# A graph network on one core: first node stage turned by a transpose and scaled by GpSimd, z of every fourth chunk kept in SBUF

## The chip, the core and the metric

The kernel runs on one core of a Trainium2 chip. The metric is the device time of one execution in microseconds; the median of three runs of the kernel before is 3446.47 us (3439.77 to 3447.5). In the text PE is TensorE, PEld its weight loads, DVE VectorE, ACT ScalarE, POOL GpSimd and SP the engine that issues most DMAs.

## What is computed

50,000 nodes with 128 features each and 50,000 edges go through a graph convolution and then through two layers of message passing, with a normalisation of each row after both parts. All arithmetic is float32. Cut to what matters:

```python
h = X * norm_src
agg = segment_sum(h[src], dst, num_segments=N) * norm_dst
gX = relu(agg @ W) + relu(X @ Wres)
out = gamma * (gX - mean(gX, axis=0)) * rsqrt(var(gX, axis=0) + eps) + beta
x = layernorm(x + out)                       # rows; this is z of the first node stage

h = x @ W_enc.T + b_enc
for l in range(2):
    m = relu(concat([h[row], h[col]]) @ msg_W1[l].T + msg_b1[l]) @ msg_W2[l].T + msg_b2[l]
    agg = segment_sum(m, col)
    h = layer_norm(h + concat([h, agg]) @ upd_W[l].T + upd_b[l]) * ln_g[l] + ln_b[l]
return layernorm(x + h @ W_out.T + b_out)
```

## The kernel before

The work is written stage after stage, with a barrier between: ranking of the edges, placing, planning, then `edges` and `conv` (the convolution, whose result g lies with features on partitions), the first node stage `nodes` (layer -1), and for each of the two layers an edge stage (`edges0`, `edges1`) and a node stage (`nodes0`, `nodes1`). Every node stage is `node_stage` with another `layer`; its flags are `conv` for the first and `final` for the last.

A node stage goes over 98 chunks of 512 nodes. A chunk is a tile of 128 partitions by 512 columns, handled as four blocks of 128 (J = 4), and is 256 KB. Tiles have rings of four buffers, so buffer b holds chunks b, b+4 and so on; PSUM tiles have two. Each engine runs its own list of steps, with a lag for each: in step s it does part A of chunk s-1, part B of chunk s-4 and so on. `pipelined` writes the list as a loop over four steps, `straight` writes every step out. Engines wait for each other by semaphores that count chunks.

In the first node stage, SP loads g (`in_a`, from `table_g`) and x (`in_x`), issues the stores of z and p, and issues load after store in one fixed order (`load` of chunk c, then `store` of chunk c-7). Of every fourth chunk (b == HELD, which is 0: 25 of the 98) g is not loaded, since it was left in the SBUF tile `held`. POOL adds the bias to `in_x` (`add_bias`, L1281). PE turns and scales g with one matmul against a diagonal matrix (`flip`, L1371), DVE adds it to x (`make_y`, L1443), takes the moments of each row (`statistics` L1454, `moments` L1460), inverts the root that ACT took (`invert` L1464), and makes the shift of the normalisation (`offset_y`, L1470), an operation on 128x4 elements with two inputs in SBUF. ACT normalises (`norm_y`, L1318) and copies z after PE has turned it (`flip_z` L1390, `copy_z` L1336). PE multiplies the turned z with two weights (`project`, L1406 and L1407), DVE takes p (`evacuate_p`, L1484) and ACT takes q (`evacuate_q`, L1342). What orders DVE's work in the steady state is this line, per chunk twelve instructions:

```python
pipelined(dve, [(make_y, 1), (stats_y, 1), (moments_y, 1), (evacuate_p, 5), (invert_y, 2), (offset_y, 2)])
```

In `nodes0` and `nodes1` PE has `update` (L1381, L1382), `flip_z` and `project`, and z of the stage before comes back from DRAM as `in_z`. POOL makes a tile `extra` in two operations (L1286, L1289). In `nodes1` the first z is loaded once more (`load_x1`, L1261, into `in_x`) and turned inside `project` (L1403) ahead of the product (L1404), DVE makes v (`make_v`, L1449), ACT writes its normalised form to `res` (`norm_v`, L1327), and SP stores `res` as the result (L1266), eleven steps behind the load.

Of the kernel before, what the change touches and what calls it, by code (L numbers as in the profile page):

```python
# [8 lines left out]
P = 128  # L9
N, E, D, L = 50000, 50000, 128, 2  # L10
J = 4
CH = P * J
# [1194 lines left out]
def node_stage(nc, m, x, out, layer):  # L1207
# [3 lines left out]
    with ExitStack() as ctx:  # L1211
# [9 lines left out]
        if conv:  # L1221
            in_x, coef, spread, diag, bias = sb("in_x"), one("coef", 8), one("spread", P), one("diag", P), one("bias", D)
        else:
            in_z, extra = sb("in_z"), sb("extra")
        if final:
            in_x, v, res, ps_x = sb("in_x"), sb("v"), sb("res"), pbank("ps_x", 2)
# [12 lines left out]
        with nc.Block() as block:  # L1239

            @block.sync
            def _(sp):
# [3 lines left out]
                def load(c, b, turn):  # L1246
# [8 lines left out]
                    else:  # L1255
                        sp.dma_start(in_z[:, b, :], m.table_z[layer][bass.ds(c * P, P), :]).then_inc(s_z[b], 16)

                def load_x1(c, b, turn):
                    if reused(c, RING):
# [13 lines left out]
                for b in range(RING):  # L1273
                    for k in ("r",) if final else ("z", "p"):
# [3 lines left out]
            def _(pool):  # L1278
# [19 lines left out]
            def _(act):  # L1298
# [23 lines left out]
                def norm_v(c, b, turn):  # L1322
                    act.wait_ge(s_rstd2, c + 1)
                    if reused(c, RING):
                        act.wait_ge(s_store["r"][b], turn * 16)
                    for j in range(J):
                        nc.scalar.activation(res[:, b, j * D:(j + 1) * D], v[:, b, j * D:(j + 1) * D], ACT.Copy,  # L1327
                                             scale=rstd2[:, b % 2, j, :]).then_inc(s_res, 1)

                def copy_z(c, b, turn):  # L1330
                    act.wait_ge(s_flip_z, c + 1)
                    if reused(c, RING):
# [3 lines left out]
                    nc.scalar.copy(z_t[:, b, :], ps_t[:, b % 2, :]).then_inc(s_z_t, 1)  # L1336
# [20 lines left out]
            def _(pe):  # L1357
                part = lambda t, b, j: t[:, b, j * P:(j + 1) * P]
                if conv:
# [4 lines left out]
                def flip(c, b, turn):  # L1364
                    if b != HELD:
                        pe.wait_ge(s_a[b], turn * 16 + 16)
                    if reused(c, 2):
                        pe.wait_ge(s_y, c - 1)
                    for j in range(J):
                        g = m.held[:, turn * CH + j * P:turn * CH + (j + 1) * P] if b == HELD else part(in_a, b, j)  # L1370
                        last = nc.tensor.matmul(part(ps_y, b % 2, j), g, diag[:], start=True, stop=True)  # L1371
                    last.then_inc(s_sum, 1)

                def update(c, b, turn):
                    pe.wait_ge(s_a[b], turn * 16 + 16)
                    pe.wait_ge(s_z[b], turn * 16 + 16)
                    if reused(c, 2):
                        pe.wait_ge(s_y, c - 1)
                    for j in range(J):
                        to = part(ps_y, b % 2, j)  # L1380
                        nc.tensor.matmul(to, part(in_a, b, j), m.uw[:, layer, :], start=True, stop=False)  # L1381
                        last = nc.tensor.matmul(to, part(in_z, b, j), m.wproj[:, layer, 2 * D:3 * D], start=False, stop=True)  # L1382
# [10 lines left out]
                def project(c, b, turn):  # L1393
                    pe.wait_ge(s_z_t, c + 1)
                    if final:
# [5 lines left out]
                    for j in range(J):  # L1401
                        if final:
                            nc.tensor.transpose(part(ps_q, b % 2, j), part(in_x, b, j), m.ident[:])  # L1403
                            last = nc.tensor.matmul(part(ps_q, b % 2, j), part(z_t, b, j), m.wout[:], start=False, stop=True, skip_group_check=True)  # L1404
                        else:
                            nc.tensor.matmul(part(ps_q, b % 2, j), part(z_t, b, j), m.wproj[:, nxt, D:2 * D], start=True, stop=True)  # L1406
                            last = nc.tensor.matmul(part(ps_p, b % 2, j), part(z_t, b, j), m.wproj[:, nxt, 0:D], start=True, stop=True)  # L1407
# [3 lines left out]
                elif final:  # L1411
                    pipelined(pe, [(flip_z, 5), (update, 1), (project, 6)])
                else:
                    pipelined(pe, [(flip_z, 4), (update, 1), (project, 5)])

            @block.vector
            def _(dve):
                if conv:
# [14 lines left out]
                    nc.vector.tensor_scalar(diag[:], m.ident[:], coef[:, 3:4], None, ALU.mult)  # L1433
# [120 lines left out]
```

## Time and profile before

| What | Before |
|---|---|
| Median of three runs | 3446.47 us |
| The profiled execution's own time | 3446.32 us |
| Its span, first to last instruction | 3444.6 us |
| PE busy | 86% of the span |
| DVE, ACT, POOL busy | 78%, 69%, 54% |
| Mean granted TensorE clock | 0.971 of full speed |
| Moved by DMA | 777.79 MB, mean 226 GB/s |

The profile has been taken from one execution. The span and the times inside it are those of that execution, 1.7 us under its own time. The busy share of an engine is a mean over stages with quite different limits, so the stages are read apart: the first node stage lies between about 1225 and 1565 us of the span, `nodes0` between about 2110 and 2515 us, and `nodes1` from about 3077 us to the end. A view by windows gives the busy time of each engine in a stretch, a view by lines the durations of one kind of instruction, and a timeline what stood ahead of an instruction and who released it.

### The profile page before, as it was taken

To read this page: it belongs to the slowest core of one execution; us is meant where nothing else is said; L and a number is where in the kernel's file an instruction comes from. 1 tells how busy PE (TensorE), PEld (TensorE's weight loads), DVE (VectorE), ACT (ScalarE), POOL (GpSimd) and SP (SyncE) were. 2 spreads that over 40 slices of the span, in tenths; PEclk is the share of its full clock that TensorE was granted. 3 is DMA by queue.
4 is the path that set the end of the run, shared out by engine and by line. 5 is a ranking of instruction groups with operands and counts; after the bars stand their busy time and mean duration, and the time that the engine had idled before them with its cause. 6 is when DMAs were issued, how large, how long until landed. Compare 5 with 4: busy or idle time off the path is not lost. (4 is left out here: it accounts for less than half of the span.)

```text
span 3444.6 us, 92529 instructions
## 1 busy us (share of the span) xinstructions
PE 2975.2 (86%) x25312; PEld 2674.1 (78%) x25312; DVE 2700.0 (78%) x8634; ACT 2379.7 (69%) x5642; POOL 1846.0 (54%) x1782
## 2 busy tenths in 40 slices
PE   4975656777767789997999998999979999989998
PEld 3753334555543378987999998999979999989998
DVE  9999967888856688885777776666657777769998
ACT  3779945777742368886777775666657777759999
POOL 0000036577755533335776776555547767766664
PEclk9999988999979989999999999999989999999999
DMA  0027635777649989997776654999977766548887
GB/s 21 2 69 229 223 103 162 221 219 215 195 139 340 346 280 355 366 356 250 225 221 208 191 158 123 327 327 326 328 239 229 221 210 194 164 129 287 296 295 240
DMA packets 460711, 777.79 MB, mean 226 GB/s; under 512 B 113689, under 2 KB 115865, under 8 KB 460393
## 3 DMA queue, kind: packets, MB, share of 16 engines
q1 hardware_dynamic: 355046, 548.85, 48.2%
q10 hardware_dynamic: 67714, 147.73, 12.5%
q0 software_dynamic: 37632, 77.15, 9.2%
q8 instruction: 178, 2.92, 0.3%
q14 instruction: 141, 1.15, 0.1%
HBM read 451.50 MB, written 321.78 MB: 224 GB/s over the span
## 5 line engine op out<-in xcount | busy, mean ns | idle before, releaser
L883 DVE SCALAR_TENSOR_TENSOR edges_acc<-edges_acc,keep,edges_ps_a 128x128 f32 (+1 forms) x2352 | 820.3, 349 | 272.1 <-issue 145.9
L851 POOL DMA_INDIRECT ring<-table_p,esrc x784 | 787.5, 1004 | 313.3 <-issue 206.0
L1011 PE MATMUL edges_ps_m<-ring,ident 128*128 x3136 | 609.7, 276 | 33.8 <-POOLq L840 33.8
L1012 PE MATMUL edges_ps_m<-edges_q_ring,edges_turned 128*128 x3136 | 608.8, 276 | 0.0
L1011 PEld LDWEIGHTS edges_ps_m<-ring,ident 128*128 128x128 f32 x3136 | 478.6, 193 | 34.7 <-ACT edges_turned L967 17.7
L1012 PEld LDWEIGHTS edges_ps_m<-edges_q_ring,edges_turned 128*128 128x128 f32 x3136 | 478.8, 193 | 0.0
L979 ACT ACTIVATE edges_msg<-edges_ps_m 128x512 f32<-128x512 f32 x392 | 234.2, 597 | 295.5 <-PE edges_ps_m L1012 294.7
L1021 PE MATMUL edges_ps_a<-edges_onehot,edges_msg 128*128 128x128 f32 x3136 | 414.0, 275 | 0.0
L851 POOL DMA_INDIRECT ring<-table_h,esrc x344 | 327.7, 953 | 138.5 <-issue 93.5
L1021 PEld LDWEIGHTS edges_ps_a<-edges_onehot,edges_msg 128*128 128x128 f32 x3136 | 381.7, 192 | 0.0
L868 DVE TENSOR_TENSOR edges_onehot<-iota,drel 128x512 f32<-128x512 f16 x441 | 305.0, 692 | 96.1 <-PE edges_ps_a L1021 94.0
L1286 POOL TENSOR_TENSOR nodes_extra<-ub,deg 128x512 f32<-128x512 f32 x196 | 203.8, 1040 | 285.8 <-DVE nodes_y L1443 244.9
L1036 PEld LDWEIGHTS edges_ps_a<-ring,edges_onehot 128*128 128x128 f32 x1568 | 195.5, 196 | 175.9 <-issue 104.1
L1381 PE MATMUL nodes_ps_y<-uw,nodes_in_a 128*128 128x128 f32 x1568 | 306.0, 277 | 19.4 <-DMA nodes_in_z<-table_z 19.4
L1382 PE MATMUL nodes_ps_y<-wproj,nodes_in_z 128*128 128x128 f32 x1568 | 305.5, 277 | 0.0
L1407 PE MATMUL nodes_ps_p<-wproj,nodes_z_t 128*128 128x128 f32 x1568 | 303.2, 275 | 0.0
L1406 PE MATMUL nodes_ps_q<-wproj,nodes_z_t 128*128 128x128 f32 x1568 | 303.1, 275 | 0.0
L1036 PE MATMUL edges_ps_a<-ring,edges_onehot 128*128 x1568 | 224.0, 287 | 90.8 <-DVE edges_acc L883 47.5
L965 ACT ACTIVATE edges_turned<-edges_d_ring,minus_lane 128x512 f32<-128x512 f16 x392 | 279.3, 712 | 21.8 <-DMA edges_d_ring<-table_d 21.6
L967 ACT ACTIVATE edges_turned<-edges_turned,one 128x512 f32<-128x512 f32 x392 | 283.1, 722 | 12.8
L1454 DVE BATCH_NORM_STATS2 nodes_st<-nodes_y 128x6 f32<-128x128 f32 x1176 | 255.6, 280 | 6.9
L1289 POOL TENSOR_TENSOR nodes_extra<-nodes_extra,bu 128x512 f32<-128x512 f32 x196 | 249.8, 1274 | 15.4
(315 smaller groups left out, 6776.2 us busy)
## 6 DMA issues: line engine op xcount, KB each, us to landing
table_z<-nodes_z_t SPq DMA_DIRECT2D x196, 256.0 KB, 5.0
table_p<-nodes_p_out SPq DMA_DIRECT2D x196, 256.0 KB
table_q<-nodes_q_out ACTq DMA_DIRECT2D x196, 256.0 KB
edges_q_ring<-table_q SPq DMA_DIRECT2D x196, 256.0 KB, 4.8
edges_d_ring<-table_d ACTq DMA_DIRECT2D x98, 512.0 KB
table_t<-edges_acc SPq DMA_DIRECT2D x196, 256.0 KB
nodes_in_a<-table_t SPq DMA_DIRECT2D x196, 256.0 KB
nodes_in_z<-table_z SPq DMA_DIRECT2D x196, 256.0 KB, 4.3
```

The costliest lines, as they stand in the source:

```text
L851: nc.gpsimd.indirect_dma_start(out=ring[:, e % RE * W:e % RE * W + P], out_offset=None, in_=table[:, :], in_offset=bass.IndirectOffsetOnAx ...
L868: nc.vector.tensor_tensor(onehot[:, i % HR, :, :], m.iota[:, 0:P].unsqueeze(1).to_broadcast([P, 4, P]), m.drel[:, 4 * i:4 * i + 4].unsquee ...
L883: nc.vector.scalar_tensor_tensor(out=to, in0=to, scalar=m.keep[:, s:s + 1], in1=ps_a[:, i % AR, where(j):where(j) + F], op0=ALU.mult, op1= ...
L967: nc.scalar.activation(to, to, ACT.Relu, bias=m.one[:], scale=-1.0).then_inc(s_turned, 1)
L1011: nc.tensor.matmul(to, m.ident[:], rows[j], start=True, stop=False)
L1012: last = nc.tensor.matmul(to, turned[:, i % QR, j * P:(j + 1) * P], slots[j], start=False, stop=True)
L1021: last = nc.tensor.matmul(ps_a[:, i % QR, j * P:(j + 1) * P], msg[:, i % QR, j * P:(j + 1) * P], onehot[:, i % HR, j, :], start=True, stop ...
L1036: last = nc.tensor.matmul(ps_a[:, i % AR, where(j):where(j) + F], onehot[:, i % HR, j, :], rows[j], start=True, stop=True)
L1381: nc.tensor.matmul(to, part(in_a, b, j), m.uw[:, layer, :], start=True, stop=False)
L1382: last = nc.tensor.matmul(to, part(in_z, b, j), m.wproj[:, layer, 2 * D:3 * D], start=False, stop=True)
L1406: nc.tensor.matmul(part(ps_q, b % 2, j), part(z_t, b, j), m.wproj[:, nxt, D:2 * D], start=True, stop=True)
L1407: last = nc.tensor.matmul(part(ps_p, b % 2, j), part(z_t, b, j), m.wproj[:, nxt, 0:D], start=True, stop=True)
```

## The change

In the first node stage `flip` becomes a transpose of g against the identity, so the diagonal matrix and the DVE instruction that makes it go. The scaling of g is now a GpSimd multiplication of the whole chunk in place, `scale_g`, with the column `coef[:, 3:4]` spread over the 512 columns; it waits for g's load (none for a held chunk) and PE's `flip` waits for it. In POOL's list it stands ahead of `add_bias`. `copy_z` of a held chunk writes to `held` in place of `z_t`, its z is not stored, and `held` lives through both layers: `update` of `nodes0` and the turn inside `project` of `nodes1` read the held chunks from it, and their loads go. In `nodes1` the tile `res` goes: `norm_v` writes over v, v is stored, and `make_v` waits for the store of four chunks before to have landed, where it waited for `norm_v` of that chunk. PE's lists of `nodes0` and `nodes1` are written out instead of looped.

```diff
@@ SP
                     else:
-                        sp.dma_start(in_z[:, b, :], m.table_z[layer][bass.ds(c * P, P), :]).then_inc(s_z[b], 16)
+                        if not (layer == 0 and b == HELD):
+                            sp.dma_start(in_z[:, b, :], m.table_z[layer][bass.ds(c * P, P), :]).then_inc(s_z[b], 16)
                 def load_x1(c, b, turn):
+                    if b == HELD:
+                        return
                     if reused(c, RING):
                         sp.wait_ge(s_proj, c - (RING - 1))
...
-                        sp.dma_start(chunk_rows(out, c), res[0:parts(c), b, :]).then_inc(s_store["r"][b], 16)
+                        sp.dma_start(chunk_rows(out, c), v[0:parts(c), b, :]).then_inc(s_store["r"][b], 16)
                         return
-                    sp.wait_ge(s_z_t, c + 1)
-                    sp.dma_start(m.table_z[nxt][bass.ds(c * P, P), :], z_t[:, b, :]).then_inc(s_store["z"][b], 16)
+                    if not (conv and b == HELD):
+                        sp.wait_ge(s_z_t, c + 1)
+                        sp.dma_start(m.table_z[nxt][bass.ds(c * P, P), :], z_t[:, b, :]).then_inc(s_store["z"][b], 16)
@@ POOL
+                def scale_g(c, b, turn):
+                    g = held(m, turn) if b == HELD else in_a[:, b, :]
+                    if b != HELD:
+                        pool.wait_ge(s_a[b], turn * 16 + 16)
+                    nc.gpsimd.tensor_tensor(g, g, coef[:, 3:4].to_broadcast([P, CH]), ALU.mult).then_inc(s_scaled, 1)
+
                 if conv:
                     pool.wait_ge(s_bias, 2)
-                    pipelined(pool, [(add_bias, 0)])
+                    pipelined(pool, [(scale_g, 0), (add_bias, 0)])
@@ ACT
                 def norm_v(c, b, turn):
                     act.wait_ge(s_rstd2, c + 1)
-                    if reused(c, RING):
-                        act.wait_ge(s_store["r"][b], turn * 16)
                     for j in range(J):
-                        nc.scalar.activation(res[:, b, j * D:(j + 1) * D], v[:, b, j * D:(j + 1) * D], ACT.Copy,
+                        nc.scalar.activation(v[:, b, j * D:(j + 1) * D], v[:, b, j * D:(j + 1) * D], ACT.Copy,
                                              scale=rstd2[:, b % 2, j, :]).then_inc(s_res, 1)
...
-                    nc.scalar.copy(z_t[:, b, :], ps_t[:, b % 2, :]).then_inc(s_z_t, 1)
+                    nc.scalar.copy(held(m, turn) if conv and b == HELD else z_t[:, b, :], ps_t[:, b % 2, :]).then_inc(s_z_t, 1)
@@ PE
                 def flip(c, b, turn):
-                    if b != HELD:
-                        pe.wait_ge(s_a[b], turn * 16 + 16)
+                    pe.wait_ge(s_scaled, c + 1)
                     if reused(c, 2):
                         pe.wait_ge(s_y, c - 1)
                     for j in range(J):
-                        g = m.held[:, turn * CH + j * P:turn * CH + (j + 1) * P] if b == HELD else part(in_a, b, j)
-                        last = nc.tensor.matmul(part(ps_y, b % 2, j), g, diag[:], start=True, stop=True)
+                        g = kept(turn, j) if b == HELD else part(in_a, b, j)
+                        last = nc.tensor.transpose(part(ps_y, b % 2, j), g, m.ident[:])
...
-                    pipelined(pe, [(flip_z, 5), (update, 1), (project, 6)])
+                    straight([(flip_z, 5), (update, 1), (project, 6)], 0, NC + 6)
                 else:
-                    pipelined(pe, [(flip_z, 4), (update, 1), (project, 5)])
+                    straight([(flip_z, 4), (update, 1), (project, 5)], 0, NC + 5)
@@ DVE
-                    nc.vector.tensor_scalar(diag[:], m.ident[:], coef[:, 3:4], None, ALU.mult)
...
                     dve.wait_ge(s_proj, c + 1)
                     if reused(c, RING):
-                        dve.wait_ge(s_res, c * J - J * (RING - 1))
+                        dve.wait_ge(s_store["r"][b], turn * 16)
```

How POOL's instructions stand in the loop of the first node stage, four chunks to a turn (`held` is the held g, then its z; `nodes_coef` the column of scales), before as - and in the change as +:

```order
-L1281 TENSOR_TENSOR nodes_in_x<-nodes_in_x,nodes_bias 128x512 x4
+L1299 TENSOR_TENSOR held<-held,nodes_coef 128x512
...
+L1285 TENSOR_TENSOR nodes_in_x<-nodes_in_x,nodes_bias 128x512
+L1299 TENSOR_TENSOR nodes_in_a<-nodes_in_a,nodes_coef 128x512
+L1285 TENSOR_TENSOR nodes_in_x<-nodes_in_x,nodes_bias 128x512
+L1299 TENSOR_TENSOR nodes_in_a<-nodes_in_a,nodes_coef 128x512
+L1285 TENSOR_TENSOR nodes_in_x<-nodes_in_x,nodes_bias 128x512
+L1299 TENSOR_TENSOR nodes_in_a<-nodes_in_a,nodes_coef 128x512
+L1285 TENSOR_TENSOR nodes_in_x<-nodes_in_x,nodes_bias 128x512
```

Each addition now stands behind a multiplication of the same chunk, and a multiplication of a held chunk stands right behind the addition of the chunk before.

SP's queue in the loop of `nodes1`, a turn of which is four steps; two steps of before:

```order
L1250 DMA nodes_in_a<-table_t 128x512
L1256 DMA nodes_in_z<-table_z 128x512
...
L1261 DMA nodes_in_x<-table_z 128x512
...
L1266 DMA out<-nodes_res 128x512
...
L1250 DMA nodes_in_a<-table_t 128x512
L1256 DMA nodes_in_z<-table_z 128x512
...
L1261 DMA nodes_in_x<-table_z 128x512
...
L1266 DMA out<-nodes_res 128x512
```

And the first two steps of the turn in the change, where the first has no `load_x1`:

```order
L1250 DMA nodes_in_a<-table_t 128x512
L1257 DMA nodes_in_z<-table_z 128x512
...
L1269 DMA out<-nodes_v 128x512
...
L1250 DMA nodes_in_a<-table_t 128x512
L1257 DMA nodes_in_z<-table_z 128x512
...
L1264 DMA nodes_in_x<-table_z 128x512
...
L1269 DMA out<-nodes_v 128x512
```

The store of v stays where the store of `res` stood, behind the load of x, which is absent in one step of four.

## Rows read from the trace of the kernel before

**Rows 1.** the page, its first line

```profile
span 3444.6 us, 92529 instructions
```

**Rows 2.** busy us by windows (x instructions): PE, PEld, DVE, ACT, POOL; PEclk; DMA share; GB/s

```profile
1300.00:1400.00 100.00, 93.52 (x802) 89.64 (x802) 87.49 (x347) 84.30 (x202) 36.64 (x30) 1.00 1.01 358
...
1400.00:1500.00 100.00, 94.14 (x811) 90.78 (x811) 86.03 (x344) 84.64 (x203) 35.99 (x29) 1.00 1.01 361
...
2200.00:2300.00 100.00, 100.00 (x900) 100.00 (x899) 65.36 (x275) 63.65 (x176) 57.65 (x51) 1.00 0.98 328
...
3200.00:3300.00 100.00, 100.00 (x903) 100.00 (x902) 98.36 (x564) 95.16 (x311) 65.28 (x58) 1.00 0.90 295
```

**Rows 3.** timeline of the first node stage, DVE and POOL: start us, us, engine, line

```profile
1380.30 0.68 DVE L1443 TENSOR_TENSOR nodes_y<-nodes_ps_y,nodes_in_x 128x512 f32<-128x512 f32 x1
...
1383.20 0.16 DVE L1470 SCALAR_TENSOR_TENSOR nodes_shift<-nodes_mv,nodes_rstd 128x4 f32<-128x4 f32 x1
...
1383.47 0.69 DVE L1443 TENSOR_TENSOR nodes_y<-nodes_ps_y,nodes_in_x 128x512 f32<-128x512 f32 x1
...
1386.23 1.27 POOL L1281 TENSOR_TENSOR nodes_in_x<-nodes_in_x,nodes_bias 128x512 f32<-128x512 f32 x1 [1.24 <-DMA nodes_in_x<-in_x]
...
1386.39 1.13 DVE L1470 SCALAR_TENSOR_TENSOR nodes_shift<-nodes_mv,nodes_rstd 128x4 f32<-128x4 f32 x1
...
1387.44 0.68 DVE L1443 TENSOR_TENSOR nodes_y<-nodes_ps_y,nodes_in_x 128x512 f32<-128x512 f32 x1
```

**Rows 4.** groups of instructions by line: count, busy us, mean ns, idle before

```profile
L1470 DVE SCALAR_TENSOR_TENSOR nodes_shift<-nodes_mv,nodes_rstd 128x4 f32<-128x4 f32 x98 | 44.8, 457 | 11.3 <-DVE nodes_rstd L1464 0.2
...
L1281 POOL TENSOR_TENSOR nodes_in_x<-nodes_in_x,nodes_bias 128x512 f32<-128x512 f32 x98 | 124.6, 1273 | 220.9 <-DMA nodes_in_x<-in_x 206.4 <-DVE nodes_bias L1436 14.4
...
L1153 POOL TENSOR_TENSOR conv_agg<-conv_sum_a,norm 128x512 f32<-128x512 f32 x98 | 100.9, 1039 | 106.7 <-DMA conv_sum_a<-table_s 83.3 <-PE conv_ps_a L1196 23.4
...
L1371 PE MATMUL nodes_ps_y<-nodes_diag,nodes_in_a 128*128 128x128 f32 x584 | 78.2, 278 | 0.0
...
L1390 PE MATMUL nodes_ps_t<-ident,nodes_z 128*128 128x128 f32 x1176 | 181.0, 277 | 26.4 <-ACT nodes_z L1318 23.0 <-ACT nodes_z L1320 2.6
```

**Rows 5.** waits between 1300 and 1500 us: us in total, times, longest

```profile
POOL nodes_in_x L1281 <- DMA nodes_in_x<-in_x: 127.4, 58, 3.9
...
DVE nodes_y L1443 <- issue: 5.5, 11, 0.5
```

**Rows 6.** timeline of the first node stage, SP's DMA issues and POOL

```profile
1400.57 0.35 SPq L1271 DMA_DIRECT2D table_p<-nodes_p_out  x1
...
1401.20 0.35 SPq L1250 DMA_DIRECT2D nodes_in_a<-table_g  x1
...
1401.74 0.61 SPq L1254 DMA_DIRECT2D nodes_in_x<-in_x  x1
...
1407.48 1.27 POOL L1281 TENSOR_TENSOR nodes_in_x<-nodes_in_x,nodes_bias 128x512 f32<-128x512 f32 x1 [3.10 <-DMA nodes_in_x<-in_x]
```

**Rows 7.** timeline of the first node stage, its first additions on POOL

```profile
1225.41 4.96 POOL L1281 TENSOR_TENSOR nodes_in_x<-nodes_in_x,nodes_bias 128x512 f32<-128x512 f32 x4 [14.45 <-DVE nodes_bias L1436]
```

**Rows 8.** timeline of nodes0, PE: two turns of z that follow each other

```profile
2302.81 0.60 PE L1390 MATMUL nodes_ps_t<-ident,nodes_z 128*128 128x128 f32 x4
...
2306.82 0.60 PE L1390 MATMUL nodes_ps_t<-ident,nodes_z 128*128 128x128 f32 x4
```

**Rows 9.** timeline of nodes1: SP, ACT, PE, DVE; last a store's median us to landing

```profile
3253.02 0.36 SPq L1266 DMA_DIRECT2D out<-nodes_res  x1
...
3255.51 0.57 ACT L1336 COPY nodes_z_t<-nodes_ps_t 128x512 f32<-128x512 f32 x1
...
3255.59 0.60 PE L1390 MATMUL nodes_ps_t<-ident,nodes_z 128*128 128x128 f32 x4
...
3255.89 0.69 DVE L1449 TENSOR_TENSOR nodes_v<-nodes_ps_q,bout 128x512 f32<-128x512 f32 x1
...
out<-nodes_res SPq DMA_DIRECT2D x97, 256.0 KB, 3.6
```

More of the change, by code:

```diff
@@ L1221, in node_stage @@
         if conv:
-            in_x, coef, spread, diag, bias = sb("in_x"), one("coef", 8), one("spread", P), one("diag", P), one("bias", D)
+            in_x, coef, spread, bias, s_scaled = sb("in_x"), one("coef", 8), one("spread", P), one("bias", D), sem("s_scaled")
         else:
@@ L1225, in node_stage @@
         if final:
-            in_x, v, res, ps_x = sb("in_x"), sb("v"), sb("res"), pbank("ps_x", 2)
+            in_x, v = sb("in_x"), sb("v")
             st2, mv2, rstd2 = small("st2", 6), small("mv2", 2), small("rstd2", 1)
@@ L1273, in _ @@
                 for b in range(RING):
-                    for k in ("r",) if final else ("z", "p"):
+                    for k in ("r",) if final else ("p",) if conv and b == HELD else ("z", "p"):
                         sp.wait_ge(s_store[k][b], 16 * slot_uses(RING, b))
@@ L1331, in copy_z @@
                     act.wait_ge(s_flip_z, c + 1)
-                    if reused(c, RING):
+                    if reused(c, RING) and not (conv and b == HELD):
                         act.wait_ge(s_proj, c - (RING - 1))
@@ L1358, in _ @@
                 part = lambda t, b, j: t[:, b, j * P:(j + 1) * P]
+                kept = lambda turn, j: m.held[:, turn * CH + j * P:turn * CH + (j + 1) * P]
                 if conv:
@@ L1375, in update @@
                     pe.wait_ge(s_a[b], turn * 16 + 16)
-                    pe.wait_ge(s_z[b], turn * 16 + 16)
+                    if layer > 0 or b != HELD:
+                        pe.wait_ge(s_z[b], turn * 16 + 16)
                     if reused(c, 2):
@@ L1379, in update @@
                     for j in range(J):
-                        to = part(ps_y, b % 2, j)
+                        to, base = part(ps_y, b % 2, j), kept(turn, j) if layer == 0 and b == HELD else part(in_z, b, j)
                         nc.tensor.matmul(to, part(in_a, b, j), m.uw[:, layer, :], start=True, stop=False)
-                        last = nc.tensor.matmul(to, part(in_z, b, j), m.wproj[:, layer, 2 * D:3 * D], start=False, stop=True)
+                        last = nc.tensor.matmul(to, base, m.wproj[:, layer, 2 * D:3 * D], start=False, stop=True)
                     last.then_inc(s_sum, 1)
@@ L1394, in project @@
                     pe.wait_ge(s_z_t, c + 1)
-                    if final:
+                    if final and b != HELD:
                         pe.wait_ge(s_x[b], turn * 16 + 16)
@@ L1402, in project @@
                         if final:
-                            nc.tensor.transpose(part(ps_q, b % 2, j), part(in_x, b, j), m.ident[:])
+                            nc.tensor.transpose(part(ps_q, b % 2, j), kept(turn, j) if b == HELD else part(in_x, b, j), m.ident[:])
                             last = nc.tensor.matmul(part(ps_q, b % 2, j), part(z_t, b, j), m.wout[:], start=False, stop=True, skip_group_check=True)
                         else:
-                            nc.tensor.matmul(part(ps_q, b % 2, j), part(z_t, b, j), m.wproj[:, nxt, D:2 * D], start=True, stop=True)
-                            last = nc.tensor.matmul(part(ps_p, b % 2, j), part(z_t, b, j), m.wproj[:, nxt, 0:D], start=True, stop=True)
+                            turned = kept(turn, j) if conv and b == HELD else part(z_t, b, j)
+                            nc.tensor.matmul(part(ps_q, b % 2, j), turned, m.wproj[:, nxt, D:2 * D], start=True, stop=True)
+                            last = nc.tensor.matmul(part(ps_p, b % 2, j), turned, m.wproj[:, nxt, 0:D], start=True, stop=True)
                     last.then_inc(s_proj, 1)
@@ L1535, in build @@
             stage("nodes", node_stage, a["x"], out, -1)
-        for l in range(L):
-            stage(f"edges{l}", edge_stage, m.table_p[l], m.table_q[l], m.table_t, False)
-            stage(f"nodes{l}", node_stage, a["x"], out, l)
+            for l in range(L):
+                stage(f"edges{l}", edge_stage, m.table_p[l], m.table_q[l], m.table_t, False)
+                stage(f"nodes{l}", node_stage, a["x"], out, l)
 def kernel(**inputs):
```

## The prediction

> **What bounds the kernel now.** I read the page first for the span [rows 1], then windows inside each node stage, since the change touches only these three, and then waits and timelines of the stage whose windows do not show a full engine.
>
> In `nodes0` and `nodes1` PE is busy for 100 of 100 us at the full granted clock, with 900 and 903 instructions [rows 2], 0.111 us each. PE's transposes of z come 4.01 us apart in `nodes0` [rows 8], and a chunk there has 36 PE instructions (16 + 16 for products, 4 transposes), 36 x 0.111 = 4.0. PE alone sets the pace of both, and no gap is left where its loop turns.
>
> The first node stage has no full engine: PE 94%, DVE 87%, ACT 84% [rows 2]. DVE has twelve instructions per chunk, so 347 and 344 in 100 us are 28.9 and 28.7 chunks, a step of 3.46 to 3.49 us. DVE's own list explains it. From one `make_y` to the next a step takes 3.17 us when the shift (L1470) takes 0.16, and 3.97 when it takes 1.13 [rows 3]. In the long one POOL's addition runs from 1386.23 to 1387.50 and the shift begins inside it, at 1386.39, and ends at 1387.52. The shift works on 128x4 elements, its mean is 457 ns [rows 4], and it is the one DVE operation of the step with two inputs in SBUF: it stands still while POOL works and ends with POOL's instruction. Of its extra 0.97 us the step shows 0.80, so some 0.17 is taken up by pauses that stand there anyway. Beside this DVE pays 5.5 us of "issue" in two hundred [rows 5], 0.095 a chunk, where its loop turns. So a step without POOL would be 3.17 + 0.095 = 3.265.
>
> If the shift falls at any time in the step, an addition of 1.27 us [rows 4] costs on average (1.27 - 0.17)^2 / 2 / T. T = 3.265 + 0.605/T gives T = 3.44, beside the 3.46 to 3.49 found. DVE waits for PE nowhere in this stretch, and POOL's wait for `in_x` (127.4 us [rows 5]) is slack. The DMA engines are at a share of 1.01 with 358 and 361 GB/s [rows 2], so they are close behind, and a rival below rests on that.
>
> **The change part by part.**
>
> *Transpose for the product by the diagonal.* A block of the old flip is two PE instructions (584 for 73 chunks of four blocks), a transpose is one (1176 for 294 chunks) [rows 4]. PE has 24 in place of 28 per chunk, 0.44 us less. DVE does not wait for PE in this stage, so I count nothing; the cover is the DVE step, and without it this would be worth up to 43 us.
>
> *Scaling on POOL.* It adds 98 multiplications of 128x512. The nearest row is L1153, also a product with an operand that repeats one value along the row, 1.04 us; the addition, with an operand that changes along the row, takes 1.27 [rows 4]. I take 1.04 and keep 1.27 as the upper bound. POOL's work per chunk becomes 2.31 us, inside a step of 3.5, so POOL is not the bound. But it is busy for two thirds of the step and the shift meets it more often. The load of g is issued at 1401.20, 0.54 us ahead of x [rows 6], so g lands first, the multiplication starts, and the addition follows at once. Where DVE gets its turn between the two, each costs by its own length: (1.10^2 + 0.87^2)/2 = 0.983, T = 3.265 + 0.983/T = 3.54. Against 3.44 by the same formula that is +0.10 us, over 98 chunks +10.0 us. With 1.27 for the product it is 1.21, T = 3.60 and +16; the lower end is the rival with no meeting at all, -18.
>
> The rows give 1.04 and 1.27 us for two kinds of second operand. The Trainium skill ("GPSIMD Engine Reference", Elementwise — side-by-side cycle accounting) has one price for any operation with two inputs, about 2.6 cycles per element, which would be an estimated 1.11 us and make the term +12; no row of this case has the new product itself, and the sum goes by 1.04.
>
> *The new wait of PE's flip.* x issued at 1401.74 is taken up at 1407.48 [rows 6], 5.74 us later, when landed and no earlier. If g takes as long it lands near 1406.9, is scaled by 1408.0, and is turned for a `make_y` that in steps of 3.2 to 3.5 is not due before 1410. Behind flip on PE stand `flip_z` and `project`, and ACT waits for those; with 0.44 us freed on PE I count 0. At the start the bias frees POOL at 1225.41 and four additions follow each other in 4.96 us [rows 7]; with four products between them this is 9.2, about the pace at which DVE uses them, and I add 0.3 for the first.
>
> *Stores and loads that go.* 25 stores of z, 25 loads in `nodes0`, 25 in `nodes1`, 256 KB each. In the layer stages the cover is PE at 100%: 0. In the first node stage a chunk moves 4.5 tiles in place of 4.75, 5% less, hidden behind DVE: 0 here, and a rival.
>
> *PE's lists written out.* A pace of 4.01 us is what the instructions need [rows 8], so no turn of a loop costs anything: 0. The first node stage is already written out on PE and no wait for PE's own code stands there.
>
> *v stored in place of `res`.* `make_v` now needs a store to have landed. A store issued at 3253.02 takes a median of 3.6 us, so lands at 3256.6; the `make_v` that will need it starts at 3255.89 now, 0.3 us after PE's step began at 3255.59 [rows 9]. So it comes about 0.8 us later. Behind it on DVE stand the statistics, whose root ACT takes before it copies z. That copy runs at 3255.51 to 3256.08, while PE, after four transposes and sixteen products (20 x 0.111 = 2.2 us), needs it at 3257.8: 1.7 us of slack. DVE has 98.4 us of work in a hundred [rows 2], so it keeps up and merely runs later. I count +0.8 once, at the end; the bounds are 0 and, if landing takes over a microsecond more, a rival.
>
> **The sum.** The profiled execution took 3446.32 us, 0.15 us below the median of three runs, its span 3444.6 [rows 1]. 3446.3 + 10.0 + 0.3 + 0.8 = 3457.4, so 3457, slower by 0.3%. A measurement of this kernel can tell some 0.2%, 7 us, from no change; the forecast's own range, 3449 to 3465, touches that.
>
> **The rivals.**
>
> *The shift waits for both POOL operations.* The four additions of the first chunks take 4.96 us, 1.24 each where one alone takes 1.27 [rows 4, 7]: the next begins before the last has ended, and then a waiting shift may find no gap. It then waits out 2.31 us: (2.31 - 0.17)^2/2 = 2.29, T = 3.265 + 2.29/T = 3.86, +0.42 a chunk, +41 us: 3488. It decides when the two come without a pause between, which the 0.54 us between the loads makes common. The Trainium skill ("GPSIMD Engine Reference", Instruction dispatch) has GpSimd's cores begin the next instruction as soon as each has done its share, which speaks for this.
>
> *The DMA queues are the bound, and faster results.* 4.75 tiles of 0.262 MB in 3.46 us are 360 GB/s, just the rate seen at share 1.01 [rows 2]. If that rate sets the pace and the meetings only fill its slack, 4.5 tiles take 3.28 us; loads land sooner, POOL's work moves to a part of the step where no shift is due, and DVE's 3.265 is reached: -18 us, 3429. Against it speaks that no engine but POOL waits for a DMA, and POOL has to fit 2.31 us of work clear of a fixed point in a step of 3.3. The Trainium skill ("HBM Reference", Specifications) gives a core about 358 GB/s of memory bandwidth, and 358 and 361 agree; by that rule the time is this rival's.
>
> *Nothing happens.* The meetings settle so that the sum of both effects is under 7 us: 3446. DVE's phase against the loads is not free, since a later shift delays the next issue of SP, and that can hold the share of shifts that meet POOL where it is.
>
> *The store wait reaches PE.* If v lands over 1 us later than its median in `nodes1`, copies come late and PE stalls; 0.3 us in each of 98 chunks is +29 us: 3476. The windows speak against it, with DMA at 0.90 there and less to move now.
>
> **How the numbers follow.** Forecast 0.40, the double wait 0.15, the DMA bound 0.17, nothing 0.20, the store wait 0.08. Of the forecast's 0.40 a quarter falls within 7 us of no change. Faster by over 0.2%: 0.17 and a little for a mild form of it, 0.21. Within: 0.20 + 0.10 and some, 0.32. Slower: 0.47. The range leaves out the ends of the two outer cases: 3430 to 3484.
>
> **What would show it.** The mean of L1470 above 457 ns and steps of DVE near 3.54 us in the first node stage would show the forecast; shifts of over 1.3 us, longer than any single POOL operation, the double wait; a mean under 300 ns and fewer GB/s, the DMA rival. `nodes0` must keep 4.01 us between transposes and `nodes1` its 903 instructions in 100 us; a stall of PE there, ended by ACT's copy of z, would show the store wait. The forecast is wrong if the first node stage grows shorter, or if the layer stages change by more than 2 us.

## The result and the profile after

| What | Before | After |
|---|---|---|
| Median of eight runs each, same chip | 3441.86 us (3438.08 to 3447.5) | 3453.86 us (3450.46 to 3462.02) |
| Ratio, 95% interval | | 1.0034 [1.0023, 1.0045] |
| The profiled execution's own time | 3446.32 us | 3450.46 us |
| Its span | 3444.6 us | 3448.7 us |

The change costs 12 us, 0.34%. The two profiled executions differ by only 4.1 us: before's lies 4.5 us above its median of eight, after's is the shortest of its eight. So this pair shows where to look, and what each part costs is left to the runs below.

The windows of after, which answer to [rows 2] (columns as there):

```profile
1300.00:1400.00 100.00, 82.52 (x690) 75.66 (x689) 88.68 (x347) 84.98 (x203) 65.27 (x58) 1.00 0.98 338
1400.00:1500.00 100.00, 81.48 (x682) 74.86 (x682) 86.77 (x338) 83.08 (x199) 63.50 (x56) 1.00 0.97 334
2200.00:2300.00 100.00, 100.00 (x900) 100.00 (x899) 65.30 (x275) 63.56 (x175) 57.66 (x51) 1.00 0.93 313
...
3200.00:3300.00 100.00, 99.58 (x895) 99.26 (x894) 97.34 (x559) 94.34 (x308) 64.89 (x56) 1.00 0.85 276
3300.00:3400.00 100.00, 99.57 (x891) 98.81 (x889) 96.76 (x552) 93.72 (x306) 63.97 (x56) 1.00 0.86 273
```

In the first node stage POOL went from 36% to 64%, PE from 94% to 82%, and the transfers from 358 and 361 to 338 and 334 GB/s. `nodes0` kept its 900 PE instructions in 100 us. `nodes1` did not keep its 903: it has 895 and 891, and PE is no longer at 100%. That was foretold as the sign of the rival in which `make_v`'s wait for a store to land, the store wait from here on, reaches PE.

The groups by line in after, beside [rows 4]:

```profile
L1285 POOL TENSOR_TENSOR nodes_in_x<-nodes_in_x,nodes_bias 128x512 f32<-128x512 f32 x98 | 124.9, 1274 | 5.4 <-DMA nodes_in_x<-in_x 5.2
L1299 POOL TENSOR_TENSOR nodes_in_a<-nodes_in_a,nodes_coef 128x512 f32<-128x512 f32 x73 | 76.0, 1041 | 107.7 <-DMA nodes_in_a<-table_g 107.7
L1479 DVE SCALAR_TENSOR_TENSOR nodes_shift<-nodes_mv,nodes_rstd 128x4 f32<-128x4 f32 x98 | 50.0, 510 | 11.3 <-DVE nodes_rstd L1473 0.2
```

The product on POOL takes 1.04 us, as estimated from L1153. The shift rose from 457 to 510 ns. A timeline of after, POOL and DVE, shows how a shift meets the two operations:

```profile
1230.11 1.04 POOL L1299 TENSOR_TENSOR nodes_in_a<-nodes_in_a,nodes_coef 128x512 f32<-128x512 f32 x1
...
1230.25 0.91 DVE L1479 SCALAR_TENSOR_TENSOR nodes_shift<-nodes_mv,nodes_rstd 128x4 f32<-128x4 f32 x1
...
1231.11 1.27 POOL L1285 TENSOR_TENSOR nodes_in_x<-nodes_in_x,nodes_bias 128x512 f32<-128x512 f32 x1
...
1232.34 1.04 POOL L1299 TENSOR_TENSOR held<-held,nodes_coef 128x512 f32 x1
...
1233.30 1.33 DVE L1479 SCALAR_TENSOR_TENSOR nodes_shift<-nodes_mv,nodes_rstd 128x4 f32<-128x4 f32 x1
1233.34 1.26 POOL L1285 TENSOR_TENSOR nodes_in_x<-nodes_in_x,nodes_bias 128x512 f32<-128x512 f32 x1
...
1234.57 1.03 POOL L1299 TENSOR_TENSOR nodes_in_a<-nodes_in_a,nodes_coef 128x512 f32<-128x512 f32 x1
```

The first shift waits out the product until 1231.15 and ends there, though an addition follows at once. The second begins 0.08 us before a product's end, misses the turn there, waits out the addition as well and ends with it at 1234.6, though a product follows at once. As a rule, then, the shift gets its turn between two POOL operations even where these leave no gap, and one that begins in the last tenth of a microsecond of an operation can miss it. The longest of 98 is 1.33 us.

The length of a stage is read from the first and the last start of one instruction of it, `make_y` for the first node stage (L1443 in before, L1452 in after) and the product for `nodes1` (L1404 and L1413), each time before and then after:

```profile
L1443 DVE TENSOR_TENSOR nodes_y<-nodes_ps_y,nodes_in_x x98: 658/691/694, 1227.5 to 1559.7; 128x512 f32<-128x512 f32 x98
...
L1452 DVE TENSOR_TENSOR nodes_y<-nodes_ps_y,nodes_in_x x98: 676/679/693, 1225.8 to 1561.3; 128x512 f32<-128x512 f32 x98
```

```profile
L1404 PE MATMUL nodes_ps_q<-wout,nodes_z_t x784: 275/275/275, 3094.5 to 3436.2; 128*128 128x128 f32 x196
...
L1413 PE MATMUL nodes_ps_q<-wout,nodes_z_t x784: 275/275/275, 3093.9 to 3440.2; 128*128 128x128 f32 x196
```

That is 335.5 us against 332.2 before, and 346.3 against 341.7. In `nodes1` the waits from 3090 to 3440 us name the store (us, times, longest):

```profile
PE nodes_ps_q L1412 <- ACT nodes_z_t L1344: 6.9, 8, 1.5
DVE nodes_v L1458 <- DMA out<-nodes_v: 5.8, 11, 1.1
```

So there are two suspects: POOL's product in the first node stage (+3.3 us in this pair) and the store wait in `nodes1` (+4.6). All the rest is 3.8 us shorter in this pair, and one pair can't tell that from the spread of executions.

### The profile page after: what moved, and what is told of

It reads as the page before. It is cut to its first block and busy times, and to the rows that moved or that the text cites. A ratio compares the mean times of both kernels' runs of the same rounds, so it can differ in the third digit from the quotient of the medians.

```text
span 3448.7 us, 91105 instructions
## 1 busy us (share of the span) xinstructions
PE 2937.4 (85%) x24920; PEld 2624.2 (76%) x24920; DVE 2702.2 (78%) x8633; ACT 2381.1 (69%) x5642; POOL 1951.3 (57%) x1880
## 5 line engine op out<-in xcount | busy, mean ns | idle before, releaser
L1391 PE MATMUL nodes_ps_y<-wproj,nodes_in_z 128*128 128x128 f32 x1368 | 266.7, 277 | 0.0
L1416 PE MATMUL nodes_ps_q<-wproj,nodes_z_t 128*128 128x128 f32 x1368 | 264.5, 275 | 0.0
L1417 PE MATMUL nodes_ps_p<-wproj,nodes_z_t 128*128 128x128 f32 x1368 | 264.5, 275 | 0.0
```

The lines of the kernel that those rows point to most:

```text
L1391: last = nc.tensor.matmul(to, base, m.wproj[:, layer, 2 * D:3 * D], start=False, stop=True)
```

## The experiments

The ratios are to the kernel before, run on the same chip beside them (23 to 35 runs of it, 5 to 12 of each kernel). A tenth of a per cent is 3.4 us. Where two kernels are compared with each other, the microseconds are the difference of their ratios unless medians are named. The lengths of the two stages are those of one profiled execution of each kernel.

| Kernel | Median us | Ratio, interval | First node stage us | `nodes1` us |
|---|---|---|---|---|
| e2_diag | 3446.48 | 1.0012 [1.0003, 1.0020] | 329.6 | 343.8 |
| e1_res | 3446.69 | 1.0017 [1.0008, 1.0026] | 333.1 | 341.7 |
| e3_vstore | 3440.78 | 0.9996 [0.9987, 1.0005] | 324.4 | 342.8 |
| e4_turn | 3449.18 | 1.0021 [1.0013, 1.0030] | 337.2 | 341.6 |
| e7_held | 3443.35 | 0.9999 [0.9990, 1.0008] | 332.4 | 341.7 |
| e5_straight | 3444.71 | 1.0005 [0.9996, 1.0014] | 329.3 | 341.7 |
| e10_v_straight | 3452.37 | 1.0028 [1.0017, 1.0038] | 327.9 | 349.6 |
| e6_noadd | 3431.16 | 0.9965 [0.9953, 0.9977] | 316.1 | 341.7 |
| e8_poolshift | 3442.09 | 1.0000 [0.9991, 1.0009] | 323.0 | 347.3 |
| e9_best | 3431.47 | 0.9965 [0.9951, 0.9978] | 320.0 | 341.7 |
| e11_shift_only | 3435.86 | 0.9979 [0.9970, 0.9987] | 319.8 | 341.7 |

**e2_diag: the old flip in the changed kernel.**

```diff
-                    pe.wait_ge(s_scaled, c + 1)
+                    if b != HELD:
+                        pe.wait_ge(s_a[b], turn * 16 + 16)
...
-                        last = nc.tensor.transpose(part(ps_y, b % 2, j), g, m.ident[:])
+                        last = nc.tensor.matmul(part(ps_y, b % 2, j), g, diag[:], start=True, stop=True)
...
-                    pipelined(pool, [(scale_g, 0), (add_bias, 0)])
+                    pipelined(pool, [(add_bias, 0)])
```

> The changed kernel with the old turn of the first node stage: a product with the diagonal matrix, no scaling on GpSimd; held z, the store of v and PE's written-out lists stay. If the scaling costs what the prediction's formula gave it, the first node stage is back at the length it had before (332 us from first to last make_y) and the time falls by some 10 us against the changed kernel. If the traces so far show the whole of it (335.5 us with the scaling), it falls by 3. If the stage is bound by the DMA queues and the 5% less that it moves now is what counts, the stage comes out below 325 us here, since nothing is added to it, and the time falls by 10 or more. The last stage must keep its 346 us in all cases.

The stage is 329.6 us, not below 325. The time is 0.22% under that of after, 7.6 us: between the two sizes. `nodes1` is 343.8, not 346.

**e1_res: `res` back in the changed kernel.**

```diff
+                    if reused(c, RING):
+                        act.wait_ge(s_store["r"][b], turn * 16)
                     for j in range(J):
-                        nc.scalar.activation(v[:, b, ...
+                        nc.scalar.activation(res[:, b, ...
...
-                        dve.wait_ge(s_store["r"][b], turn * 16)
+                        dve.wait_ge(s_res, c * J - J * (RING - 1))
```

> The changed kernel with res back in nodes1, so that make_v waits for norm_v again and not for a store (to fit it, extra has two buffers there in place of four, and the moments of the convolution lie in a tile that is freed after the first node stage). If the wait for the store is what lengthened nodes1, PE has its 903 instructions in 100 us again, first to last product is 342 us in place of 346, and the time falls by 4 to 5 us. If PE's written-out list is what lengthened it, it stays at 346 and the time with it.

341.7 us, 903 instructions in each hundred, 0.17% or 5.8 us under after: the store wait, and not the list alone, lengthened `nodes1`.

**e3_vstore: only the store of v, in the kernel before** (the same lines the other way round).

> The kernel before with this one part of the change: res goes, v is normalised in place and stored, make_v waits for the store of four chunks before. Nothing else changes. If the wait for the store reaches PE: PE below 900 instructions in 100 us of nodes1, first to last product near 346 us (341.7 before), time up by 4 to 5 us, or a little more, since here all loads of z are still made and landings are later. If not: 342 us and no change.

The second of the two cases: 342.8 us and no change of the time. So the store wait alone is nearly free, as the prediction had it, and in the changed kernel it is not.

**e4_turn: only the transpose and POOL's scaling, in the kernel before** (the lines of e2_diag the other way round).

> The kernel before with this one part of the change: the flip of the first node stage is a transpose and GpSimd scales g; z is still stored and loaded, res is there. Prediction's formula: mean shift up from 457 ns and steps of DVE up by 0.10 us, 10 us in all. As the traces of the changed kernel show it: mean shift 510, +3 us. If the smaller traffic of the changed kernel hid a part of the cost, it is here more than 3, since the stage moves its 4.75 tiles a chunk as before.

+0.21%, 7.2 us; mean shift 520 ns, stage 337.2. The time agrees with the 7.6 of e2_diag. Its interval, 4.5 to 10.3 us, leaves out 3, and 10 lies at its end.

**e7_held: e1_res and e2_diag together**, so that only held z and the written-out lists are left.

> The changed kernel with both costly parts undone: diagonal product in the flip and no scaling, res back in nodes1. What is left of the change is the z of every fourth chunk that stays in SBUF (fewer stores and loads) and PE's written-out lists. If the costs are the scaling and the store wait and nothing else, the time is that of the kernel before within 4 us, first node stage 324 to 332 us as in the runs without scaling, nodes0 384.5, nodes1 341.7. If the saved traffic is worth something by itself, 5 us or more below before. If the written-out lists cost something, above before, with nodes0 or nodes1 longer.

No change. The held z with the written-out lists saves nothing by itself, as the prediction counted.

**e5_straight: only the written-out lists, in the kernel before.**

```diff
-                    pipelined(pe, [(flip_z, 5), (update, 1), (project, 6)])
+                    straight([(flip_z, 5), (update, 1), (project, 6)], 0, NC + 6)
```

> The kernel before with this one part of the change: PE's lists of nodes0 and nodes1 are written out in place of a loop of four steps. Prediction: nothing (nodes0 384.6 us from first to last make_y, nodes1 341.7, PE 900 and 903 instructions in 100 us, the time within 3 us of before). If loading PE's code in the written-out form collides with the other transfers, PE falls below 900 in 100 us and the time rises by 2 us or more.

No change that can be told, both layer stages as before.

**e10_v_straight: e3_vstore and e5_straight together.** The store wait alone and the list alone cost nothing that can be told, so the question was what makes the store wait cost something in the changed kernel.

> The kernel before with two parts of the change: v stored in place of res, and PE's lists of nodes0 and nodes1 written out; z is stored and loaded as before. In the runs so far make_v's wait for the store costs nodes1 1 us with the looped list and all loads, and 2 to 6 us with written-out list and held z together. If the transfers of PE's code in the written-out form (28 packets in nodes1 in place of 6) delay single landings of stores, nodes1 is 344 us or more here and PE has under 900 instructions in 100 us in some windows. If it is the held z (no load of z in one step of four, so uneven loads), nodes1 stays at 342 to 343 here.

`nodes1` is 349.6 us and the time is up by 0.28%, 9.6 us, where each of the two parts alone cost nothing that can be told. The waits of `nodes1` and, of the list of DMA queues, the packets of code (packets, MB, share of 16 engines) in e10_v_straight:

```profile
DVE nodes_v L1447 <- DMA out<-nodes_v: 8.6, 15, 1.2
```

```profile
q8 instruction: 28, 0.46, 0.5%
```

and with the looped list in e3_vstore:

```profile
DVE nodes_v L1447 <- DMA out<-nodes_v: 3.6, 4, 1.7
```

```profile
q8 instruction: 5, 0.08, 0.1%
```

A code packet, a transfer of PE's instructions on queue q8, comes about every 14 us in e10_v_straight. One meeting in the timeline of e10_v_straight, first the store's issue, then `make_v` of four chunks on, and PE:

```profile
3183.74 0.36 SPq L1266 DMA_DIRECT2D out<-nodes_v  x1
...
3189.37 0.69 DVE L1447 TENSOR_TENSOR nodes_v<-nodes_ps_q,bout 128x512 f32<-128x512 f32 x1 [0.85 <-DMA out<-nodes_v]
...
3192.47 0.56 ACT L1334 COPY nodes_z_t<-nodes_ps_t 128x512 f32<-128x512 f32 x1
...
3193.09 0.33 PE L1401 MATMUL nodes_ps_q<-ident,nodes_in_x 128*128 128x128 f32 x1 [0.83 <-ACT nodes_z_t L1334]
```

and the queues of its stretch from 3186 to 3187 us:

```profile
q1 hardware_dynamic: 138, 0.25, 83.7%
q8 instruction: 1, 0.02, 6.0%
```

6.0% of 16 engines in 1 us is 0.96 us of one engine, taken while the store issued at 3183.74 is under way. The chain of waits has that store (start, us) and `make_v` behind it:

```profile
3183.74 5.61 DMA out<-nodes_v
...
3189.37 0.69 DVE nodes_v L1447
```

It takes 5.61 us where the median is 3.7. DVE waits 0.85 us, the copy of z is late, and PE stands still for 0.83. Between 3130 and 3420 us this kernel has 11 waits of `make_v` for a store, and each of them ends 2.6 to 5.2 us behind the start of a microsecond in which the queues show a code packet. The other four of the stage's 15 waits, at its two ends, stand 7 us or more behind the last packet of q8. The landings say the same of the stage as a whole: of the 73 stores whose landing the trace of e10_v_straight gives, 23 have a code packet of some queue under way between issue and landing, and 8 of the 9 landings over 4.5 us are among these 23; in e3_vstore 6 stores meet one, and the only 2 landings over 4.5 us are among them. That both parts are needed is shown; that the packets do it rests on these places and counts, since no run moved the packets alone.

**e6_noadd: POOL's addition left out.** The bias is missing in y; `make_y` waits for x itself.

```diff
-                    dve.wait_ge(s_added if conv else s_extra, c + 1)
+                    dve.wait_ge(s_x[b] if conv else s_extra, turn * 16 + 16 if conv else c + 1)
...
-                    pipelined(pool, [(add_bias, 0)])
```

> The kernel before without GpSimd's addition of the bias in the first node stage (left out, so y lacks the bias): make_y waits for the load of x itself. PE, DVE, ACT and the 4.75 tiles a chunk stay as they were. The prediction's formula has a step of 3.265 without GpSimd: first node stage 317 us from first to last make_y in place of 324 to 332, every shift at 0.16 us, the time 10 to 18 us below before. If the transfers set the pace at about 360 GB/s, the stage stays at 330 (3.44 a step).

The shift by lines, and a window:

```profile
L1465 DVE SCALAR_TENSOR_TENSOR nodes_shift<-nodes_mv,nodes_rstd 128x4 f32<-128x4 f32 x98 | 16.0, 163 | 11.2
```

```profile
1400.00:1500.00 100.00, 98.13 (x847) 94.90 (x846) 83.76 (x363) 87.51 (x212) 0.00 (x0) 1.00 1.03 377
```

316.1 us for 97 steps are 3.26 a step over the whole stage, and 363 instructions, twelve a step, are 3.31 in the window; the formula had 3.265. The transfers ran at 377 GB/s, so 360 was no bound.

**e8_poolshift: the shift made by POOL in the changed kernel.**

```diff
+                    nc.gpsimd.tensor_tensor(minus[:, b % 2, :, :], mv[:, b, :, 0:1], m_one[:].unsqueeze(2).to_broadcast([P, J, 1]), ALU.mult).then_inc(s_minus, 1)
+                    pool.wait_ge(s_minus, c + 1)
+                    nc.gpsimd.tensor_tensor(shift[:, b % 2, :, :], minus[:, b % 2, :, :], rstd[:, b % 2, :, :], ALU.mult).then_inc(s_shift, 1)
...
-                    pipelined(pool, [(scale_g, 0), (add_bias, 0)])
+                    pipelined(pool, [(scale_g, 0), (add_bias, 0), (offset_y, 3)])
...
-                    pipelined(dve, [(make_y, 1), (stats_y, 1), (moments_y, 1), (evacuate_p, 5), (invert_y, 2), (offset_y, 2)])
+                    pipelined(dve, [(make_y, 1), (stats_y, 1), (moments_y, 1), (evacuate_p, 5), (invert_y, 2)])
```

> The changed kernel with the shift of the first node stage made by GpSimd (as two small products on 128x4, with a minus one and with the inverted root) in place of DVE, so that DVE has no operation with two inputs in SBUF left there; GpSimd still scales and adds. If the wait of the shift for GpSimd is what makes DVE's steps longer than its own work, a step falls from 3.46 us to what DVE needs for the other eleven instructions and its loop, 3.27 - 0.16 = 3.1, or to the next limit, transfers of 4.5 tiles at 360 GB/s, 3.28: first node stage 305 to 320 us in place of 335, the time down by 15 to 30 us against the changed kernel. If GpSimd's work delays DVE in some other way, or the transfers set the pace now, the stage stays at 330 or more.

323.0 us, 12.5 less than after, and 11.7 us less in time: the shift on DVE was where POOL's work cost time. It stays 3 us above the expected stretch and short of the 15 to 30 us, because other waits come up (1300 to 1500 us):

```profile
DVE nodes_p_out L1498 <- PE nodes_ps_p L1426: 27.8, 50, 1.6
PE nodes_ps_t L1408 <- ACT nodes_z L1337: 26.9, 53, 1.6
ACT nodes_z L1337 <- POOL nodes_shift L1308: 19.4, 32, 1.5
```

DVE now waits for PE, which waits for ACT, which waits for the shift on POOL. `nodes1` keeps the loss of the store wait, 347.3.

**e9_best: e7_held with the shift on POOL.**

> The kernel of the run that keeps z in SBUF, turns by the diagonal product and stores res, with the shift on GpSimd as in the run beside it. Same theory: DVE's step without a stall, 3.1 to 3.28 us, first node stage 305 to 320 us, and nothing lost in nodes1: the time 12 to 25 us below before. PE has 28 instructions a chunk of 0.111 us, 3.1 us, and may become the bound: then it is 3.1 to 3.2 a step all the same. Rival: the stage is bound by transfers at 360 GB/s, 3.28 a step, 318 us; then this and the kernel with the scaling on GpSimd have the same first node stage.

3431.47 us, 0.35% or 12 us under before and 0.7% under the changed kernel: the best version of this study. The time and the 320.0 us of the stage both lie at the weak end of what was expected. Taking the shift off DVE is worth as much without the scaling (e7_held to e9_best) as beside it (after to e8_poolshift), 11.7 us both times.

**e11_shift_only: the kernel before with the shift on POOL.**

> The kernel before with the shift of the first node stage on GpSimd and nothing else changed: all of z stored and loaded, looped lists, diagonal product, res. It stands against the run with z held beside the same shift (first node stage 320 us, 3431 in all). If that stage is then bound by the transfers, 4.75 tiles in place of 4.5 make it 5% longer here: 332 to 337 us, and the time is that of before. If DVE or PE set the pace, the stage is 316 to 322 us here too and the time within 4 us of that run's.

319.8 us with all of z stored, against 320.0 with a quarter of it held: transfers do not set the pace of this stage. The medians differ by 4.4 us, a little over the 4 expected, but the intervals of the two ratios overlap.

## Why the prediction was right, and with which wrong terms

The sum was 11.1 us and the result is 12. That the total agrees is luck: one term was too large and another too small. The two together are the whole cost, since e7_held, which has neither, stands at 0.9999. The time of 3457 against 3453.86 is further off because the sum stood on an execution 4.5 us above before's later median.

**The scaling: forecast +10.0, measured about 7.** Three pairs of kernels differ by it: e4_turn and before 7.2, after and e2_diag 7.6, e1_res and e7_held 6.2. Each pair is uncertain by 3 to 5 us, so only the three together speak for 7 and against 10. The mechanism holds: with POOL empty every shift takes 0.163 us and the step is close to what the formula gave; with the shift taken off DVE the loss goes. The mis-sized term is what a stall adds to the step. All kernels with the shift on DVE, in one table (busy time and mean of the shift from the groups by line):

| Kernel | POOL does | Shift busy us | Mean ns | Stage us |
|---|---|---|---|---|
| e6_noadd | nothing | 16.0 | 163 | 316.1 |
| e3_vstore | addition | 32.1 | 328 | 324.4 |
| e10_v_straight | addition | 38.1 | 389 | 327.9 |
| e5_straight | addition | 39.4 | 402 | 329.3 |
| e7_held | addition | 40.3 | 412 | 332.4 |
| e2_diag | addition | 40.7 | 415 | 329.6 |
| before | addition | 44.8 | 457 | 332.2 |
| e1_res | addition, product | 48.8 | 498 | 333.1 |
| after | addition, product | 50.0 | 510 | 335.5 |
| e4_turn | addition, product | 50.9 | 520 | 337.2 |

The stage grows with the stalls. With the addition alone the mean over six executions is 400 ns and 329.3 us: beside e6_noadd, 23.2 us more of shifts lengthen the stage by 13.2. With both it is 509 ns and 335.3 us: 33.9 and 19.2. Both give 0.57 us of stage for each us of stall.

The prediction took all of it. A shift caught at some time before the end of a POOL operation takes that time in place of its own 0.16 us, so (1.27 - 0.17)^2 / 2 / T is already the mean stall, and the 0.17 us that its own long step shows to be taken up by pauses did not come off as well. In [rows 3] the shift begins 1.11 us before the addition ends, and the step grows by 0.80, 0.31 less. With 0.31 in place of 0.17 the same formula gives steps of 3.40 and 3.47 us, an estimated +7.2 us for the scaling, beside the measured 7.

The stalls themselves came out a little longer than forecast, 0.24 us in the mean beside 0.18 with the addition alone and 0.35 beside 0.28 with both, and their difference nearly as forecast, 0.11 beside 0.10. Part of what takes up the rest is DVE's issue pause where its loop turns. It is longer with POOL empty than the 5.5 us of [rows 5], as the waits of e6_noadd between 1300 and 1500 us show; the remainder was not settled:

```profile
DVE nodes_y L1438 <- issue: 8.8, 19, 0.6
```

Of the product's own price the Trainium skill ("GPSIMD Engine Reference", Elementwise — side-by-side cycle accounting) gave an estimated 1.11 us; the 1.04 measured here decides.

The table also says why the pair of traces showed only 3.3 us: the same code of the first node stage ran for 324.4 to 332.2 us in four kernels (329.6 and 332.4 in the two that also hold z), and before is at the top of that. The prediction had fitted its formula to one execution of that spread.

**The wait of `make_v` for the store: forecast +0.8, measured about 5.** After and e1_res differ by 5.8, e2_diag and e7_held by 4.5, each uncertain by 4 to 5 us. The length of `nodes1` shows it more sharply: it is 341.6 to 341.7 us in all eight executions without the store wait, before's among them, and 346.3, 343.8 and 347.3 in the three kernels that have it with written-out lists and held z (after, e2_diag, e8_poolshift). By the prediction's own sign, a layer stage changed by more than 2 us, the forecast is wrong in this part. The step that failed is the choice of the median landing, 3.6 us, with "1.7 us of slack": single landings come up to 2 us later. That DVE "keeps up" failed with it. With 98% of work in `nodes1` it can make up an estimated 0.06 us of a delay in a step of 3.5 (1.6%), so a late `make_v` would stay late until the next late landing, and that one reach PE; this chain is argued from DVE's load and was not followed from chunk to chunk. The prediction's zero for the written-out lists is right alone (e5_straight) and wrong beside this wait (e10_v_straight, 9.6 us; with z held the two pairs above have less, which lies near the spread and was not followed). What happened is the rival of the store wait at a sixth of its price.

**The counted zeros and the start.** `nodes0` (900 in 100 us) and the held z (e7_held) hold. No run has the transposes without the scaling; that PE's old product was not in the way is read from e6_noadd, where it fits into steps of 3.3 us. The 0.3 us for the start came as forecast. It is counted from the bias, which frees POOL, to the first `make_y`, before and then after:

```profile
1225.04 0.29 DVE L1436 COPY nodes_bias<-nodes_ps_q 128x128 f32<-128x128 f32 x1 [0.96 <-PE nodes_ps_q L1361]
...
1227.49 0.69 DVE L1443 TENSOR_TENSOR nodes_y<-nodes_ps_y,nodes_in_x 128x512 f32<-128x512 f32 x1 [2.17 <-PE nodes_ps_y L1371]
```

```profile
1223.07 0.29 DVE L1445 COPY nodes_bias<-nodes_ps_q 128x128 f32<-128x128 f32 x1 [0.96 <-PE nodes_ps_q L1370]
...
1225.81 0.69 DVE L1452 TENSOR_TENSOR nodes_y<-nodes_ps_y,nodes_in_x 128x512 f32<-128x512 f32 x1 [2.45 <-PE nodes_ps_y L1379]
```

That is 2.45 us and 2.74.

**The double wait** of 2.31 us is refuted: no shift waits out two whole operations. The longest in after, 1.33 us, is just over the prediction's mark of 1.3; it is the shift shown above, which met the end of a product and a whole addition. In the three kernels with the scaling on POOL and the shift on DVE (after, e1_res, e4_turn) 75 of 294 shifts begin inside a POOL operation that has the next one right behind it. Of these, 68 do not wait for the next operation, and 7, which begin within 0.09 us of the end of the first, wait it out as well. The Trainium skill ("GPSIMD Engine Reference", Instruction dispatch) was taken to speak for this rival; POOL's operations do overlap here, by 0.04 us (the addition at 1231.11 begins before the product ends at 1231.15), and all but those 7 shifts found their turn nonetheless.

**The transfers as the bound** are refuted by e6_noadd and by e11_shift_only beside e9_best: 358 and 361 GB/s in [rows 2] were what the pace of DVE asked for, and e6_noadd moved 377 for 100 us. The Trainium skill ("HBM Reference", Specifications) has about 358 GB/s as a core's share where two cores stream, and in the same place about 425 for a core that streams alone. This kernel runs on one core, so the prediction leaned on the wrong one of the two figures; 377 agrees with the page as a whole.

**Nothing happens** is refuted by the interval, which begins at 1.0023.

## What to carry to other kernels

Where DVE has a small operation with two inputs in SBUF, each microsecond of GpSimd work beside it adds to the chance of a meeting, and moving that small operation to GpSimd can be worth more than moving a large one off it (here 11.7 us against 7.6). A buffer that is freed by a store's landing needs slack for a late landing and not for the median, above all behind an engine that is nearly full and can't catch up. Two parts that each cost nothing alone may cost together, so test the pair before a zero is counted twice.

## What the runs showed of the hardware

A shift of 128x4 elements that meets a GpSimd operation is held until the end of that operation, and in 68 of 75 cases it did not wait for one that followed without a gap. It took 0.16 us alone and up to 1.33 us held. A code packet of 0.46 MB / 28 = 16 KB held one DMA engine for 0.96 us where it was looked at, and PE's written-out list of 98 chunks fetches one about every 14 us; of the nine landings over 4.5 us in that stage, beside a median of 3.7, eight had a code packet under way. And a share of DMA engines of 1.01 at 360 GB/s was not full: the same stage ran at 377 GB/s with a share of 1.03.
